# Start of a fused transformer-and-graph kernel: transposes ahead of the conditions, and weight loads moved behind the score stacks

## What was changed

The steps of the loop keep their work. In the first two steps:

- before the first conditions, TensorE issues 11 products of the identity, then the transposes of the first `x` tile; then the conditions, then 4 warm-up products (10 stood behind the transposes before);
- the high part of `nT` is written from PSUM by two affine activations, ahead of the float32 `nT`, in place of a rounding copy of the float32 `nT`;
- `ow1` and all of `gw` but its first 256 KB are loaded behind the score stacks of the first batch, ahead of `gsq` and `w2`;
- ScalarE makes the high part of `ow1` in step 2, directly ahead of that of `gsq`, and no longer at the end of step 1; VectorE makes its low part after the first head outputs, no longer ahead of the row maxima;
- 6 warm-up products stand ahead of the first scores, where 9 stood.

```diff
+WARM = 11
...
                     sp.dma_start(edge[:], edge_w.rearrange("(o l) -> o l", o=1)
                                  .to_broadcast([P, NL + 1])).then_inc(w_row, 16)
-                    sp.dma_start(ow1_f32, ow1_w).then_inc(w_ow1, 16)
-                    sp.dma_start(gw[:], gat_w[:, :, 3 * D:8 * D]).then_inc(w_gat, 16)
+                    sp.dma_start(gw[:, :, 0:D], gat_w[:, :, 3 * D:4 * D]).then_inc(w_gat, 16)
...
                         sp.dma_start(quest_scr, quest_rows[:]).then_inc(quest_out, 16)
-
+                        sp.dma_start(ow1_f32, ow1_w).then_inc(w_ow1, 16)
+                        sp.dma_start(gw[:, :, D:], gat_w[:, :, 4 * D:8 * D]).then_inc(w_gat2, 16)
                         sp.dma_start(gsq_f32, gat_w[:, :, 0:3 * D]).then_inc(w_gsq, 16)
                         sp.dma_start(w2_f32, w2_w).then_inc(w_w2, 16)
...
-                    for k in range(ND):
-                        nc.scalar.activation(nT_f32[:, k], bk[5][:, k * L:(k + 1) * L], ACT.Identity,
-                                             bias=ada[:, 0, 2 + k, bass.ds(h, 1)],
-                                             scale=ada[:, 0, k, bass.ds(h, 1)]).then_inc(nT_done, 1)
-                    act.wait_ge(nT_done, ND * (h + 1))
-                    nc.scalar.activation(nT[0], nT_f32, ACT.Copy).then_inc(nT_hi, 1)
+                    def affine(dst, k):
+                        return nc.scalar.activation(dst[:, k], bk[5][:, k * L:(k + 1) * L], ACT.Identity,
+                                                    bias=ada[:, 0, 2 + k, bass.ds(h, 1)],
+                                                    scale=ada[:, 0, k, bass.ds(h, 1)])
+
+                    if a is None:
+                        affine(nT[0], 0)
+                        affine(nT[0], 1).then_inc(nT_hi, 1)
+                    for k in range(ND):
+                        affine(nT_f32, k).then_inc(nT_done, 1)
+                    if a is not None:
+                        act.wait_ge(nT_done, ND * (h + 1))
+                        nc.scalar.activation(nT[0], nT_f32, ACT.Copy).then_inc(nT_hi, 1)
...
                 if a is not None and b is None:
+                    act.wait_ge(w_ow1, 16)
+                    weight_parts(ow1_f32, ow1[0])
                     act.wait_ge(w_gsq, 16)
                     weight_parts(gsq_f32, gsq[0])
...
                     nc.scalar.activation(quest_rows[:], bk[4][0:B, 0:D], ACT.Copy).then_inc(quest_done, 1)
-                    act.wait_ge(w_ow1, 16)
-                    weight_parts(ow1_f32, ow1[0])
...
-                    dve.wait_ge(nT_hi, 1)
+                    dve.wait_ge(nT_done, ND)
                     nc.vector.tensor_tensor(nT[1], nT_f32, nT[0], ALU.subtract).then_inc(nT_lo, 1)
...
                     rows_normalised()
-                    if a is not None:
-                        weight_parts(4, ow1_f32, ow1)
...
                 heads_out(0)
                 if a is not None and b is None:
+                    weight_parts(4, ow1_f32, ow1)
                     weight_parts(5, gsq_f32, gsq)
                     weight_parts(6, w2_f32, w2)
...
+            pe.wait_ge(w_col, 16)
+            for _ in range(WARM):
+                mm(bk[0][:, 0:P], ident, ident, start=True, stop=True)
+            pe.wait_ge(ln1, 5)
+            transpose_tokens(bk[5], xt).then_inc(xnT_psum, 1)
             pe.wait_ge(w_cond, 16)
-            pe.wait_ge(w_col, 16)
             conditions(0)
+            pe.wait_ge(w_hi, 1)
+            keep_warm(4, bk[0])
...
                             if b is None:
                                 pe.wait_ge(quest_done, 1)
-                                keep_warm(9, bk[0])
+                                keep_warm(6, bk[0])
...
-                    if j == 2 and h is not None:
+                    if j == 2 and h is not None and a is not None:
                         pe.wait_ge(ln1, 5 * (h + 1))
                         transpose_tokens(bk[5], xt).then_inc(xnT_psum, 1)
-                        if a is None:
-                            pe.wait_ge(w_hi, 1)
-                            keep_warm(10, bk[0])
...
                 if b is not None:
+                    if a is not None:
+                        pe.wait_ge(w_gat2, 16)
                     pe.wait_ge(kv_done, ND * (b + 1))
```

More of the change, by code:

```diff
@@ L209, in build @@
         w_cond, w_cond2, w_qkv, w_ow1 = sem("w_cond"), sem("w_cond2"), sem("w_qkv"), sem("w_ow1")
-        w_w2, w_gat, w_gsq = sem("w_w2"), sem("w_gat"), sem("w_gsq")
+        w_w2, w_gat, w_gat2, w_gsq = sem("w_w2"), sem("w_gat"), sem("w_gat2"), sem("w_gsq")
         w_col, w_row, w_mask = sem("w_col"), sem("w_row"), sem("w_mask")
```

## What the kernel has to compute

```python
def transformer(x, cond, ...):                    # x: (8, 256, 256), cond: (8, 256)
    ss = cond @ w_adaln1.T + b_adaln1             # scale and shift of each batch ("conditions")
    n = layernorm(x) * (1 + scale) + shift
    q, k, v = n @ wq.T + bq, n @ wk.T + bk, n @ wv.T + bv      # 16 heads of 16
    x = x + softmax(q k^T / 4) v @ wo.T + bo      # wo and w1: "ow1"
    n = adaln2(x)
    return x + gelu(n @ w1.T + b1) @ w2.T + b2

def graph(v, q, adj, ...):                        # q is cond, adj: (8, 256, 256, 11)
    self_feat = concat(v, q) @ W_self.T + b_self  # W_self for v: in "gsq", for q: first part of "gw"
    out = self_feat
    for d in range(2):                            # Wq[d] in "gsq"; Wk[d], Wout[d] in "gw"
        out += attention of all 256 nodes over the first 20, masked and biased by adj
    return v + relu(out)
```

## Baseline

| what | value |
|---|---|
| median of 3 executions (lowest, highest) | 453.01 us (451.66, 454.51) |
| profiled execution: its own time, its span | 452.2 us, 450.4 us |
| busy share of the span: PE, PEld, DVE, ACT, POOL | 92%, 82%, 78%, 54%, 37% |
| PE busy, 40 slices of 11.3 us, first six | 3 9 6 9 9 9 (tenths) |
| granted TensorE clock, first six slices | 9 9 5 9 9 9 (tenths) |
| DMA rate, first six slices | 259 328 242 3 170 74 GB/s |
| sizes moved: `ow1`, `gw`, `gsq`, `w2` | 1280, 1280, 768, 1024 KB |
| sizes moved: one `QS` or `KS` copy (six in all a batch), one `x` tile | 256 KB each |

### Its profile

How to read it: one execution, slowest core, us unless ns; L and a number is a source line. 1 busy time by engine, 2 the same in 40 slices (tenths; PEclk the granted TensorE clock), 3 DMA queues, 4 the chain that set the end, 5 groups by cost and what they waited for, 6 DMA issues and landing times.

```text
span 450.4 us, 10447 instructions
## 1 busy us (share of the span) xinstructions
PE 416.5 (92%) x3684; PEld 371.5 (82%) x3684; DVE 349.9 (78%) x775; ACT 243.1 (54%) x475; POOL 167.5 (37%) x180
## 2 busy tenths in 40 slices
PE   3969999999999999999999999999999999989995
PEld 3856799879896898779897998789887998679884
DVE  1577568968988789868988789868997799868564
ACT  6336536564736564656636564656646472647223
POOL 7710116042633245043623255043704252334524
PEclk9959999999999999999999999999999999999999
DMA  7980620045001520053001610052001600110000
GB/s 259 328 242 3 170 74 1 1 120 126 25 3 49 129 67 24 1 149 91 23 1 48 166 50 1 16 154 71 23 1 53 164 23 4 26 54 23 1 2 23
DMA packets 19705, 31.46 MB, mean 70 GB/s; under 512 B 2256, under 2 KB 12000, under 8 KB 19424
## 3 DMA queue, kind: packets, MB, share of 16 engines
q1 hardware_dynamic: 19680, 31.13, 24.0%
HBM read 16.16 MB, written 2.11 MB: 41 GB/s over the span
## 4 chain that ended last, share of the span: by engine, by line
issue 37%; PE 27%; POOL 17%; DVE 11%; DMA 4%; ACT 2%; POOLq 1%; SPq 1%; DVEq 0%
PE bk L1003 6%; POOL hT_lo_part L431 4%; POOL s L471 3%; PE bk L1028 3%; PE bk L1118 3%; PE bk L1080 3%; PE bk L1012 2%; PE bk L1152 2%; PE bk L1053 2%; DMA KS<-mask_scratch 2%; DVE mx L742 2%; POOL acc L460 1%; POOL x L440 1%; PE bk L994 1%; POOL x L464 1%
## 5 line engine op out<-in xcount | busy, mean ns | idle before, releaser
L742 DVE TENSOR_REDUCE mx<-bk 128x2 f32<-128x512 f32 x128 | 84.1, 684 | 8.2 <-PE bk L1053 7.8
L1053 PE MATMUL bk<-KS,QS 126*128 126x256 f32 x256 | 54.0, 299 | 5.0 <-DVE mx L742 4.1
L1080 PE MATMUL bk<-QS,KS 128*128 128x256 f32 x256 | 53.7, 302 | 0.3
L451 POOL TENSOR_TENSOR adj_i<-adj_i,edge 128x880 f32<-128x880 f32 x8 | 15.3, 1919 | 100.8 <-DVE cnt L768 100.8
L611 ACT ACTIVATE cw_f<-bk 128x512 f32<-128x512 f32 x64 | 36.3, 595 | 26.4 <-PE bk L1080 25.5
L1053 PEld LDWEIGHTS bk<-KS,QS 126*128 126x128 f32 x256 | 39.4, 194 | 9.8 <-DVE mx L742 8.1
L471 POOL TENSOR_TENSOR s<-s,mx 128x320 f32<-128x320 f32 x32 | 23.3, 729 | 60.7 <-DVE mx L893 60.7
L1080 PEld LDWEIGHTS bk<-QS,KS 128*128 128x128 f32 x256 | 37.7, 188 | 9.8 <-issue 5.7
L611 ACT ACTIVATE PT_late<-bk 128x512 f32<-128x512 f32 x64 | 36.3, 596 | 7.1 <-PE bk L1080 6.1
L431 POOL TENSOR_TENSOR hT_lo_part<-hT_lo_part_f,cw 128x512 fp32r<-128x512 f32 x24 | 32.0, 1334 | 17.4 <-DVE cw L793 17.2
L514 ACT ACTIVATE hT_lo_part_f<-bk,col 128x256 f32<-128x256 f32 x64 | 26.8, 472 | 16.4 <-PE bk L1003 15.8
(11 more groups left out here) (153 smaller groups left out, 1122.0 us busy)
## 6 DMA issues: line engine op xcount, KB each, us to landing
QS<-qp SPq DMA_DIRECT2D x24, 256.0 KB, 4.3
KS<-kp SPq DMA_DIRECT2D x24, 256.0 KB, 3.6
adj_i<-in_adj SPq DMA_DIRECT2D x8, 440.0 KB, 3.3
xt<-in_x SPq DMA_DIRECT2D x8, 256.0 KB, 3.2
x<-in_x SPq DMA_DIRECT2D x8, 256.0 KB, 2.7
out<-acc SPq DMA_DIRECT2D x8, 256.0 KB, 2.2
ow_lo_f<-in_ow_w SPq DMA_DIRECT2D x1, 1280.0 KB, 10.7
gw<-in_gat_w SPq DMA_DIRECT2D x1, 1280.0 KB, 14.2
```

Source lines behind the costliest of these rows:

```text
L742: nc.vector.tensor_reduce(mx[:, t, n:n + 2], S_BK[j % 2][:].rearrange("p (h q) -> p h q", h=2), AX_X, ALU.max).then_inc(max_done, 1)
L1053: last = mm(S_BK[j % 2][:, i * L:(i + 1) * L], QS[0:SCORE_K, n + i, t * P:(t + 1) * P], KS[0:SCORE_K, n + i, :], start=True, stop=True)
L1080: last = mm(ST_BK[n % 2][:, t * L:(t + 1) * L], KS[:, n, t * P:(t + 1) * P], QS[:, n, :], start=True, stop=True)
```

## A guess before measuring

The DMA queue was taken to bound the kernel where the change acts. Maxima landing 3.1 us earlier, less half a microsecond on VectorE, was summed to about 2.7 us won: likeliest 450.3 us, range 447.3 to 452.8.

## Measured

Change in run time: +0.61%.

The changed kernel takes 455.32 us (median of 20 executions, 453.51 to 457.19) against 452.28 us for the kernel before (20 executions, 450.34 to 454.51). The ratio is 1.0061, with a 95% interval of 1.0045 to 1.0078: slower by 0.6%, some 3 us. The forecast was 450.3 us. The span of the profiled execution is 453.5 us, against 450.4 us.

A forecast was written before the change was run, and what follows sets the result against it.

The forecast's parts named there:

- the new start: Before the first scores: projections gain perhaps 1 us more from a warmer clock and the earlier high part of `nT`.
- the freed queue: Ahead of the score stacks: 2.3 MB less to load, 6.3 us at 362 GB/s; first scores at about 23.5 us.
- the four late loads: Between stacks and first maxima copy: 4.1 MB drain at 33 to 34 us; maxima land about 34 us, 3.1 us won.
- ScalarE rounds `ow1` and `gsq`: After the second maxima near 31 us: 2.32 and 1.47 us, first exponential at about 34.8 us instead of 37.91 us.
- VectorE's moved subtraction: In the second step: may cost half a microsecond.
- the way to a slower time: Loads drain late, TensorE idles behind the maxima, its clock falls, first exponential later: about 455 us; slower by over 1%: 0.05.

## Afterwards

### Why the prediction was wrong

The cause of the slower time is where the making of the high and the low part of `ow1` (the weights `wo` and `w1` together) was put, not the loads and not the new start. ScalarE's rounding of `ow1` (2.33 us) now stands between the second row maxima and the first exponential, where ScalarE was the last to be ready; VectorE's subtraction (2.81 us) stands between two head outputs that TensorE waits for. With the parts of the larger piece (`w1`, 1024 of the 1280 columns) moved behind the last exponential and behind the attention rows, and all else as changed, the kernel took 450.21 us, against 452.33 us for the kernel before (ratio 0.9971, 0.9948 to 0.9995) and 455.32 us for the changed one. With the loads and the parts back at their old places and only the new start kept it took 452.50 us.

Point by point:

- Forecast: the freed queue (2.3 MB, 6.3 us at 362 GB/s) brings the first scores to about 23.5 us, some 5 us earlier, because the copies then land about as fast as they are issued. This is the step that failed. The scores came at 26.96 us against 28.72 us, 1.76 us earlier. Most of the freed transfer time turned into an idle queue: from 12 to 16.7 us it moved 8 to 10 GB/s, since no stack copy can be issued before q is projected and split; the first went out at 16.22 us. The six copies into the score stacks `QS` and `KS`, the next `x` tile and the mask row were then issued from 15.5 us to 21.9 us (the mask row at 21.31 us, before the change at 21.37 us), and moved at 239 to 258 GB/s with the engines busy 0.87 to 1.05 of the time, not at 362 GB/s. The mask row, the last to land, then took 5.61 us against 7.30 us before, which is nearly all of the 1.76 us. With the late loads held back until the stacks had landed it took 4.34 us and the scores started at 26.11 us, so contention with these loads is the smaller share of the 3.5 us that are missing (0.6 to 1.3 us, from one execution).
- Forecast: the new start is worth perhaps 1 us. It was worth nothing that could be measured on its own (ratio 0.9998, 0.9982 to 1.0014); what it is worth with the loads moved is not shown, as no run kept the old start with them. The warm-up did make the conditions faster (1.70 us in place of 3.58 us), and the first q products started at 11.97 us instead of 14.09 us. But TensorE then waited 1.4 us for VectorE's third low part, and the clock, at its lower level by 10.5 us, stayed there until 16.7 us. The first 24 products of q and k took 5.42 us, where they had taken 3.61 us; the key products ended 0.3 us earlier, not 2.1 us. The lines of the two chains, after and before:

```profile
7.24 0.44 PE bk L1001 x4
7.67 1.70 PE bk L1027 x16
...
11.97 1.19 PE bk L1010 x4
...
13.17 4.22 PE bk L1010 x20
```

```profile
7.43 3.58 PE bk L1020 x16
...
14.09 3.61 PE bk L1003 x24
```

- Forecast: the four late loads drain at 33 to 34 us and the maxima land behind them at about 34 us, 3.1 us earlier than before. The last load landed at 36.6 us, and TensorE could use the maxima at 35.84 us, against 37.15 us before: 1.3 us won. TensorE waited 0.60 us for them, less than for the exponential that came after. TensorE's first shifted scores after and before:

```profile
35.84 0.73 PE L1093 MATMUL bk<-QS,KS 128*128 128x256 f32 x4 [0.60 <-DMA QS<-mxp]
...
37.15 0.74 PE L1080 MATMUL bk<-QS,KS 128*128 128x256 f32 x4
```

- Forecast: ScalarE rounds `ow1` and `gsq` one behind the other after the second maxima, so the first exponential starts at 34.8 us. The mechanism was right and the time was not: 38.34 us. The miss of 3.5 us is the 3.5 us by which the scores came later than forecast (26.96 against 23.5 us). The forecast thus rested on one landing time; with 1.76 us won, 2.33 us more on ScalarE is a loss. A late first exponential alone is not the whole of it: with only the new start kept it came at 38.35 us too, and the kernel took no longer than before.
- Forecast: VectorE's moved subtraction may cost half a microsecond. This term was too small: it cost 1.42 us in the trace. The products of the exponentials with v (head products) of the last eight heads started at 54.98 us against 51.89 us, 3.09 us later, where the first ones were only 1.67 us later (44.56 against 42.89 us). VectorE stood on the chain with `ow1`, `gsq` and `w2` in a row. The subtraction of `w2` itself took 3.37 us in place of 2.29 us, behind a GpSimd addition that had begun before it; with the low part of `w1` moved away it took 2.29 us again. VectorE's timeline, then GpSimd's and TensorE's:

```profile
46.04 2.81 DVE L727 TENSOR_TENSOR ow_lo<-ow_lo_f,ow_hi 128x2560 fp32r<-128x2560 f32 x1
48.77 1.75 DVE L727 TENSOR_TENSOR gsq_lo<-gsq_lo_f,gsq_hi 128x1536 fp32r<-128x1536 f32 x1
50.44 3.37 DVE L727 TENSOR_TENSOR w_lo<-w_lo_f,w_hi 128x2048 fp32r<-128x2048 f32 x1
...
50.05 1.62 POOL L465 TENSOR_TENSOR x<-x,row 128x512 f32<-128x512 f32 x1 [17.05 <-DMA x<-in_x]
...
54.98 1.07 PE L1162 MATMUL bk<-PT_late,VS 128*32 128x256 f32 x16 [1.25 <-DVE OT L863]
```

- The forecast named the way to a slower time: TensorE idles, its clock falls, and the first exponential comes later than before, about 455 us. Most of that happened, with ScalarE in the place of the maxima's copy as the main cause of the idling. TensorE waited 1.44 us for the first exponential, with little to do from 37.4 to 39 us, and ran at 0.50 from 41 to 44 us, where the kernel before ran at 1.00. Six products of the next q took 1.28 us there, against 0.71 us before. This wait and the lower clock together cost 1.24 us: the exponential was 0.43 us late, the first head products 1.67 us. The forecast gave slower by over 1% a chance of 5% and within 1%, where the measured 0.6% lies, 73%; but its range ended at 452.8 us, under the 453 us of the kernel before, and so left a slower kernel out. That was too narrow: the gain was one landing time of 5 us, and the cost stood in the profile of before already (2.32 us on ScalarE).

The sum in the trace: 1.76 us won at the scores; 2.19 us lost on ScalarE up to the first exponential, 1.24 us by the wait and the clock, 1.42 us on VectorE. That makes 3.09 us slower, and the spans differ by 3.1 us. The forecast's own sum was 3.1 us won less 0.5 us, thus 2.6 us and not 2.7 us; that slip changes nothing.

What stays rough is the size of VectorE's share in the timed runs. With only its low part of `w1` moved away the kernel took 452.90 us, ratio 1.0023 (0.9998 to 1.0047), against 1.0061 for the changed one: some 1.7 us of the loss went, 0.6 to 2.9 us by the first interval alone, while that of the changed kernel (1.0045 to 1.0078) overlaps it a little; the trace of the changed kernel says 1.42 us. No run moved ScalarE's part alone, so its share is known only from the trace and as what is left.

### What to carry to other kernels

A load moved behind a wait takes the work on it along: price the conversion at its new place, between the two instructions that it will stand between, on the engine that is last to be ready there. Freed bandwidth is worth something only from the moment that the next transfer can be issued; look up that moment first, and take the rate from rows of the same kind of copy. Split a conversion by its first use: the 256 columns needed in this step stay, the 1024 needed in the next one go into a gap.

### What the runs showed of the hardware

- A VectorE subtraction of two SBUF operands (128x2048) takes 2.29 us, and 3.37 us when a GpSimd addition on SBUF had begun 0.39 us earlier: from the end of that addition (51.67 us) to its own end (53.81 us) are 2.14 us, nearly the whole of 2.29 us. The addition waits in the same way: it began at 50.05 us, while the subtraction of `gsq` ran, and ended 1.15 us after that one's end (50.52 us). With the low part of `w1` moved away it began at 50.84 us, while the subtraction of `w2` ran (49.66 us, its full speed of 2.29 us), took 2.25 us, and again ended 1.15 us after the subtraction's end. The Trainium skill ("SBUF — State Buffer", section SBUF: two separate sides) states that the two engines share a pair of ports, and that of a VectorE instruction with two SBUF inputs and a GpSimd instruction that reads SBUF the one that comes second blocks fully; the traces agree with that in both orders. No run took the GpSimd addition away, so this is read from times alone.
- While the copies into the score stacks ran, the transfer engines were busy 0.87 to 1.05 of the time at 239 to 258 GB/s, while the loads of weights from 9 to 10.5 us ran at 425 GB/s.
- In the kernel before, pairs of the first products of q follow each other every 0.43 us until 15.6 us and every 0.24 us after 15.9 us. These are the spacings of the two levels of the clock (in the changed kernel 0.43 us at a granted 0.50 from 41 to 44 us, in the kernel before 0.24 us at 1.00), yet the granted clock of the window 13.9 to 15.6 us reads 1.00. At the very start of this trace the spacing of products tells more than that column.
